# Last layer: attention output computed feature-major with values stationary in 32-column strips, and the row totals by a product with ones

## The diff under test

The product of probabilities and values is turned round. The values (32 columns of a head) are stationary and the transposed probabilities (128 columns) are moving, and the four heads of a half write to four strips of 32 partitions of one bank, so that the output comes out with features on partitions. A second product of the same form, with a block of ones in place of the values, writes each row total to all 32 partitions of its head's strip; VectorE inverts that whole bank (128x512) and scales with it. The output is no longer transposed. The low half of the output is made by GpSimd instead of VectorE. The value bias is folded into the output bias in the first layer by one small product. Queries, keys and values are made in the score banks, the tokens of a group are transposed one turn earlier and in the score banks too, and the order of the work in a turn changes on all engines.

```diff
@@ build
-        c.v_aug = sb("v_aug", [128, GB, H, HD + 1])
+        c.ones = sb("ones", [128, HD])
+        c.v = sb("v", [128, GB, D])
@@ layer0, once
+            for k in range(C):
+                last = pe.matmul(pW[0][:, 0:D], bv_wide[:, k, :], straight_raw[3][:, k, :], start=(k == 0),
+                                 stop=(k == C - 1))
...
+            dve.tensor_tensor(c.bias3[:], pW[0][:, 0:D], c.bias3[:], ALU.add).then_inc(bias3_ready, 1)
@@ layer3, TensorE
-            def turn_outputs(U):
-                pe.wait_ge(o_ready, (U + 1) * UB)
-                for k in range(C):
-                    for b in range(UB):
-                        last = pe.transpose(pT[1][:, (k * UB + b) * N:(k * UB + b) * N + N],
-                                            o[:, b, k * 128:k * 128 + 128], c.ident[:])
-                last.then_inc(ot_ready, 1)
...
-            def attend(g, e, b):
+            def attend(g, e):
                 U = 2 * g + e
-                for r in range(HR):
-                    if b == 0:
-                        pe.wait_ge(probT_ready, U * HR + r + 1)
-                    for k in range(C):
-                        at, m = (k * HR + r) * (HD + 1), b * C + k
-                        last = pe.matmul(pJ[b][:, at:at + HD + 1], probT[:, r, m * N:m * N + N],
-                                         c.v_aug[:, e * UB + b, k * HR + r, :], start=True, stop=True)
+                pe.wait_ge(v_taken, g * 2 + 1 + e)
+                pe.wait_ge(probT_ready, U * HR + HR)
+                need(pe, o_ready, U)
+                for b in range(UB):
+                    for k in range(C):
+                        at, m = (k * UB + b) * N, b * C + k
+                        for r in range(HR):
+                            head = (k * HR + r) * HD
+                            last = pe.matmul(pO[r * HD:r * HD + HD, at:at + N],
+                                             c.v[:, e * UB + b, head:head + HD], probT[:, r, m * N:m * N + N],
+                                             start=True, stop=True)
                 last.then_inc(pv_ready, 1)
+
+            def sum_probabilities(U):
+                for b in range(UB):
+                    for k in range(C):
+                        at, m = (k * UB + b) * N, b * C + k
+                        for r in range(HR):
+                            last = pe.matmul(pT[0][r * HD:r * HD + HD, at:at + N], c.ones[:],
+                                             probT[:, r, m * N:m * N + N], start=True, stop=True)
+                last.then_inc(summed, 1)
...
             def probabilities(U, p, heads):
                 for r in heads:
                     pe.wait_ge(prob_ready, U * HR + r + 1)
+                    if r == 0:
+                        need(pe, spread_ready, U)
...
             def turn(g, e):
-                if later:
-                    turn_outputs(U - 1)
...
+                probabilities(U, e, (0, 1))
+                if nxt:
+                    scores(*nxt)
+                probabilities(U, e, (2, 3))
+                if not isinstance(g, int) or U > 0:
+                    project_outputs(U - 1)
+                pe.wait_ge(probT_ready, U * HR + HR)
+                sum_probabilities(U)
+                attend(g, e)
+                if e == 0 and exists(g + 1):
+                    queries_and_keys(g + 1)
+                elif exists(g + 1):
+                    values(g + 1)
+                    if exists(g + 2):
+                        turn_tokens(g + 2)
...
+            scores(0, 0)
+            turn_tokens(1)
@@ layer3, ScalarE
             def take_outputs(U):
-                act.wait_ge(ot_ready, U + 1)
-                for k in range(C):
-                    act.activation(oT[0][:, k, :], pT[1][:, k * UB * N:(k + 1) * UB * N], ACT.Identity,
-                                   bias=c.bv[:, k:k + 1]).then_inc(oT_hi_ready, 1)
+                act.wait_ge(o_ready, U + 1)
+                need(act, w_ready, U)
+                act.activation(flat(oT[0][:]), o[:], ACT.Copy).then_inc(oT_hi_ready, 1)
@@ layer3, GpSimd
+            def low_outputs(U):
+                pool.wait_ge(oT_hi_ready, U + 1)
+                need(pool, w_ready, U)
+                pool.tensor_tensor(flat(oT[1][:]), o[:], flat(oT[0][:]).bitcast(F32), ALU.subtract
+                                   ).then_inc(oT_lo_ready, 1)
@@ layer3, VectorE
-            def outputs(U, graphs):
-                for b in graphs:
-                    heads = pJ[b][:, 0:H * (HD + 1)].rearrange("p (h d) -> p h d", d=HD + 1)
-                    dve.wait_ge(pv_ready, U * UB + b + 1)
-                    dve.reciprocal(rtotal[:, b, :].unsqueeze(2), heads[:, :, HD:HD + 1]).then_inc(rtotal_ready, 1)
-                    dve.wait_ge(rtotal_ready, U * UB + b + 1)
-                    need(dve, ot_ready, U)
-                    dve.tensor_tensor(o[:, b, :].rearrange("p (h d) -> p h d", d=HD), heads[:, :, 0:HD],
-                                      bcast(rtotal[:, b, :], HD), ALU.mult).then_inc(o_ready, 1)
...
+            def invert_totals(U):
+                dve.wait_ge(summed, U + 1)
+                need(dve, o_ready, U)
+                dve.reciprocal(spread[:], pT[0][:]).then_inc(spread_ready, 1)
+
+            def scale_outputs(U):
+                dve.wait_ge(pv_ready, U + 1)
+                dve.wait_ge(spread_ready, U + 1)
+                need(dve, oT_hi_ready, U)
+                need(dve, oT_lo_ready, U)
+                dve.tensor_tensor(o[:], pO[:], spread[:], ALU.mult).then_inc(o_ready, 1)
...
             def turn(g, e):
+                if nxt:
+                    mask(U + 1, 0)
+                    mask(U + 1, 1)
+                    maxima(U + 1, 0)
+                    maxima(U + 1, 1)
+                    mask(U + 1, 2)
+                if not isinstance(g, int) or U > 0:
+                    add_outputs(U - 1, (U - 1) * UB, g if e else g - 1)
+                if nxt:
+                    mask(U + 1, 3)
+                    maxima(U + 1, 2)
+                    maxima(U + 1, 3)
+                if e == 0 and exists(g + 2):
+                    norm(g + 2)
+                invert_totals(U)
+                scale_outputs(U)
+                if e and exists(g + 2):
+                    take_tokens(g + 2)
```

More of the change, by code:

```diff
@@ L128, in _ @@
             pool.memset(c.ident[:], 0.0).then_inc(cleared, 1)
+            pool.memset(c.ones[:], 1.0).then_inc(cleared, 1)
             pool.memset(c.eps[:], EPS).then_inc(cleared, 1)
@@ L245, in layer0 @@
         straight_raw = [sb(k, [128, C, D]) for k, _ in straight]
+        bv_wide = sb("bv_wide", [128, C, 128])
         biases = 4 + len(b_raw)
@@ L254, in layer0 @@
         (straight_landed, gated_landed, biases_landed, sums_ready, turned_ready, gated_hi, gated_lo, straight_hi,
[L255 removed]
+         straight_lo, biases_ready, last_bhw_ready, bv_wide_ready, bv_out_ready, bias3_ready) = map(sem, (
             'straight_landed', 'gated_landed', 'biases_landed', 'sums_ready', 'turned_ready', 'gated_hi', 'gated_lo',
[L257 removed]
+            'straight_hi', 'straight_lo', 'biases_ready', 'last_bhw_ready', 'bv_wide_ready', 'bv_out_ready',
+            'bias3_ready'))
         (normed, rows_ready, rows_taken, t_ready, hT_ready, s_ready, w_ready, hw_ready, bhw_ready, leak_ready, lrelu_ready, e_ready, top_ready,
@@ L373, in _ @@
             turn_weights((4,))
+            pe.wait_ge(straight_landed, len(straight) * 16)
+            pe.wait_ge(bv_wide_ready, C)
+            pe.wait_ge(gated_lo, 3)
+            for k in range(C):
+                last = pe.matmul(pW[0][:, 0:D], bv_wide[:, k, :], straight_raw[3][:, k, :], start=(k == 0),
+                                 stop=(k == C - 1))
+            last.then_inc(bv_out_ready, 1)
             pe.wait_ge(gth.h_ready, GB)
@@ L497, in _ @@
             act.mul(c.bq[:], b_raw['bq'][:], float(HD) ** -0.5).then_inc(biases_ready, 1)
+            for k in range(C):
+                act.activation(bv_wide[:, k, :], c.ident[:], ACT.Identity, scale=0.0, bias=c.bv[:, k:k + 1]
+                               ).then_inc(bv_wide_ready, 1)
             take_weights((4,))
@@ L664, in _ @@
             low_weights((4,))
+            dve.wait_ge(biases_landed, biases * 16)
+            dve.wait_ge(bv_out_ready, 1)
+            dve.tensor_tensor(c.bias3[:], pW[0][:, 0:D], c.bias3[:], ALU.add).then_inc(bias3_ready, 1)
 class Gated:
@@ L867, in take_value @@
 def take_value(act, c, bank, half):
-    return act.activation(c.v_aug[:, 2 * half:2 * half + 2, :, 0:HD].rearrange("p b h d -> p (b h) d"),
-                          bank[:].rearrange("p (m d) -> p m d", d=HD), ACT.Copy)
+    return act.activation(c.v[:, 2 * half:2 * half + 2, :].rearrange("p b d -> p (b d)"), bank[:], ACT.Copy)
 def layer2(nc, c, gat, att):
@@ L1242, in layer3 @@
     UB = GB // 2
+    M = UB * C
     with ExitStack() as ctx:
@@ L1248, in layer3 @@
         qT, kT = att.qT, att.kT
[L1249 to L1254, removed]
```

(261 more changed lines are left out.)

2 lines of the change are left out of this document (removed).

## The computation

```python
q = (x @ Wq + bq).reshape(b, n, H, HD)          # b, n, d = 64, 128, 256; H, HD = 8, 32
k = (x @ Wk + bk).reshape(b, n, H, HD)
v = (x @ Wv + bv).reshape(b, n, H, HD)
scores = jnp.einsum('bqhd,bkhd->bhqk', q, k) / jnp.sqrt(jnp.float32(HD))
scores = scores + (1.0 - adj)[None, None, :, :] * -1000000000.0
attn = jax.nn.softmax(scores, axis=-1)
out = jnp.einsum('bhqk,bkhd->bqhd', attn, v).reshape(b, n, d)
return out @ Wo + bo
```

## Where the time went without the edit

| | |
|---|---|
| median of 3 runs | 1602.9 us (1602.16 to 1604.1) |
| span of the profiled execution | 1600.6 us |
| TensorE busy (PE) | 1528.0 us, 95% |
| TensorE weight loads (PEld) | 1311.3 us, 82% |
| VectorE busy (DVE) | 1055.5 us, 66% |
| ScalarE busy (ACT) | 930.6 us, 58% |
| GpSimd busy (POOL) | 426.5 us, 27% |
| mean granted TensorE clock | 0.979 of full speed |

### Its profile

How to read it: one execution, slowest core, us unless ns; L and a number is a source line. 1 busy time by engine, 2 the same in 40 slices (tenths; PEclk the granted TensorE clock), 3 DMA queues, 4 the chain that set the end, 5 groups by cost and what they waited for, 6 DMA issues and landing times. The chain is left out here.

```text
span 1600.6 us, 27599 instructions
## 1 busy us (share of the span) xinstructions
PE 1528.0 (95%) x9557; PEld 1311.3 (82%) x9557; DVE 1055.5 (66%) x2076; ACT 930.6 (58%) x1732; POOL 426.5 (27%) x463
## 2 busy tenths in 40 slices
PE   5999879999999999999999999998999999999997
PEld 3666679788888888888888888887989889889887
DVE  3899989656757567575675756757556655655653
ACT  4888856556656565565655656554454555545543
POOL 2699968200001000010000100002233333333331
PEclk9999989999999999999999999998899999999998
DMA  9000000000000000000000000000000000000000
GB/s 307 11 1 0 0 1 0 1 1 1 1 0 0 0 0 0 0 0 0 0 0 0 0 0 0 1 0 1 14 14 20 20 13 20 20 13 20 20 13 27
DMA packets 23083, 21.59 MB, mean 13 GB/s; under 512 B 3328, under 2 KB 22144, under 8 KB 23040
## 3 DMA queue, kind: packets, MB, share of 16 engines
q1 hardware_dynamic: 23040, 21.05, 4.1%
HBM read 12.66 MB, written 8.39 MB: 13 GB/s over the span
## 5 line engine op out<-in xcount | busy, mean ns | idle before, releaser
L198 POOL TENSOR_TENSOR l_ve<-l_mv,eps 128x4 f32<-128x4 f32 x32 | 16.0, 500 | 778.5 <-DVE l_mv L190 778.5
L1484 POOL TENSOR_TENSOR l_logit<-l_logit,l_top 128x512 f32<-128x512 f32 x128 | 130.6, 1042 | 302.0 <-DVE l_top L1531 302.0
L1163 DVE TENSOR_TENSOR l_aT_lo<-l_pT,l_aT_hi 128x512 fp32r<-128x512 f32 x94 | 63.6, 690 | 123.9 <-ACT l_aT_hi L1078 123.9
L1461 ACT ACTIVATE l_probT<-l_pT 128x512 f32<-128x512 f32 x128 | 73.3, 598 | 120.3 <-PE l_pT L1367 120.2
L1378 PE MATMUL l_pJ<-v_aug,l_probT 128*128 128x33 f32 x1024 | 122.8, 276 | 0.0
L1378 PEld LDWEIGHTS l_pJ<-v_aug,l_probT 128*128 128x128 f32 x1024 | 122.7, 196 | 0.0
L1548 DVE SCALAR_TENSOR_TENSOR l_oT_lo<-l_pT,bv,l_oT_hi 128x256 fp32r<-128x256 f32 x64 | 28.0, 479 | 137.3 <-ACT l_oT_hi L1445 137.3
L1171 DVE TENSOR_TENSOR l_d<-l_hv,l_hT 128x1024 f32<-128x1024 f32 x48 | 58.9, 1227 | 75.3 <-ACT l_hv L1086 74.8
L1086 ACT ACTIVATE l_hv<-l_pH,bh 128x512 f32<-128x512 f32 x96 | 66.2, 690 | 68.7 <-PE l_pH L945 68.7
L1092 ACT ACTIVATE l_hT_hi<-l_hT 128x512 fp32r<-128x512 f32 x64 | 39.6, 633 | 103.3 <-DVE l_hT L1179 103.3
L985 PEld LDWEIGHTS l_pT<-adjT,l_nat 128*128 128x128 f32 x752 | 90.1, 192 | 5.3 <-issue 2.7
(11 more groups left out here) (252 smaller groups left out, 4617.7 us busy)
## 6 DMA issues: line engine op xcount, KB each, us to landing
x_stream<-in_x SPq DMA_DIRECT2D x16, 512.0 KB, 8.5
out<-x_stream SPq DMA_DIRECT2D x32, 256.0 KB, 2.1
l_raw_w<-in_L_gnn_w_w SPq DMA_DIRECT2D x3, 512.0 KB, 8.6
l_raw_u<-in_L_gnn_u_w SPq DMA_DIRECT2D x2, 256.0 KB, 8.9
a_bc<-in_L_gnn_a SPq DMA_DIRECT2D x1, 256.0 KB, 4.4
W<-in_L_gnn_W SPq DMA_DIRECT2D x1, 256.0 KB, 5.4
l_L_gnn_Wq<-in_L_gnn_Wq SPq DMA_DIRECT2D x1, 256.0 KB, 8.8
l_L_gnn_Wk<-in_L_gnn_Wk SPq DMA_DIRECT2D x1, 256.0 KB, 8.4
```

Source lines behind the costliest of these rows:

```text
L1163: dve.tensor_tensor(aT[1][:, k, :], pT[k][:], aT[0][:, k, :].bitcast(F32), ALU.subtract).then_inc(a_lo_ready, 1)
L1461: act.activation(probT[:, r, :], pT[r % 2][:], ACT.Copy).then_inc(probT_ready, 1)
L1484: pool.tensor_tensor(logit[:, r], logit[:, r], bcast(top[:, r], N), ALU.subtract).then_inc(shifted, 1)
```

## Timing with the edit

Slower: a run takes 0.6% more time than it did.

| | before | after |
|---|---|---|
| median | 1602.96 us (1602.16 to 1604.1, 4 runs) | 1611.95 us (1611.42 to 1612.23, 4 runs) |
| ratio to before | | 1.006, interval 1.0046 to 1.0073 |
| span of the profiled execution | 1600.6 us | 1610.0 us |
| mean granted TensorE clock | 0.979 | 0.962 |

What follows compares the result with a forecast made beforehand. VectorE, at about 24 us of 27 a group, was taken to cap the gain. From 1602.96 us, sixteen groups at 2.6 us gain 42 and about 8 is given back: 1569 us, range 1546 to 1605.

Steps and rivals of the forecast that it cites:

- TensorE sets the pace of the last layer: Last layer before the change: a group of four graphs takes 29.80 us, with TensorE busy 28.82 of it.
- The strip products: Last layer's attention products on TensorE: 128 in four column strips, about 50 ns each, 6.4 us, gaining 1.9 us a group.
- The rival: Attention products on TensorE: strips don't overlap, 128 at 116 ns take 14.8 us instead of 8.3, 1705 us; slower had 0.23.
- The inverse of 512 elements: VectorE's reciprocal of the totals, twice a group: 5 to 9.5 ns an element, 2.7 to 5 us, say 3.9.
- VectorE caps the gain: Last layer: VectorE comes to about 24 us of 27 a group; the next turn's first transposes wait for its inverse.
- The new order drops a chain: Last layer: without the chain from outputs through transposes to projection, TensorE saves some 0.7 us of idle time a group.
- Ahead of the loop and at the end: Outside the middle groups: end inverse in the open, two more token transposes ahead and folded bias give back about 8 us.

## Review

### Why the prediction was wrong

The prediction was 1569 us, about 34 us faster; measured were 1612 us, 9 us slower. The main cause: the new order closes a chain of waits through VectorE's inverse of a whole bank and ScalarE's fixed order, 30.72 us long for a group of four graphs, where a group had taken 29.80 before at TensorE's pace. With one line of ScalarE's order moved, so that the rounding of the output stands behind the keys, values and tokens, the same change took 1534.0 us, 4.3% faster than before.

- *TensorE sets the pace of the last layer.* It did before the change: busy 28.82 of 29.80 us a group. After it no longer did: busy 25.44 of 30.72, and with the product of the totals made twice (1.47 us more TensorE work a group) a group still took 30.75 us.
- *The strip products cost about 50 ns each, against 116 ns for the old form, and give 1.9 us a group.* The direction held and the size was too small: 28 ns each, 128 of them 3.6 us instead of 7.4 for the old products and 0.9 for the dropped transposes, which gives 4.7 us. TensorE's busy time of a group bears this out where the clock is 1.00 before and after: 28.82 us before, 23.82 with the change and ScalarE's order moved. The rival, strips that run one after another at 116 ns and end at 1705 us (1707 by its own figures), did not occur.
- *The inverse of 512 elements takes 2.7 to 5 us, say 3.9.* It took 3.35 us. VectorE was put at about 24 us a group and was busy 22.68.
- *VectorE caps the gain at about 27 us a group, because the next turn's first transposes wait for the inverse.* This is the step that failed. The wait that it named is there but short: TensorE stood idle 0.54 us before the first transposes of one turn and 0.79 us before those of the other. It left out the longer one: the scores after the transposes waited for what ScalarE had queued behind the output that is scaled with the inverse. VectorE stood idle for 8.04 us of a group while the results that it waited for were held up behind its own: 22.68 busy and 8.04 idle make the 30.72. The prediction added up VectorE's work and left some 3 us for waits; with ScalarE's order changed that is what the waits became, 3.23 us, and the group took 25.80.
- *The new order drops a chain and saves 0.7 us of TensorE's idle time.* It dropped the chain through the output's transposes and made a worse one: TensorE's idle time went from 1.0 to 5.3 us a group. In the first turn the granted clock also fell after this idle time, to a mean of 0.70 over the next 5.65 us; the output projection ran at the 1.2 GHz level and VectorE waited 1.56 us for it. With ScalarE's order changed the clock stayed at 1.00 and this wait was gone; what the clock costs by itself no run separates.
- *Ahead of the loop and at the end about 8 us are given back.* The middle groups explain the outcome without it: twelve group lengths took 12.5 us more, the beginning and the end together about 3 us less than before.

That the inverse lies on the chain was shown by itself: with a copy of the same bank in its place, 0.68 us for 3.35, the kernel took 1531.8 us and a group 25.87. And the four normalisations that the change placed just before the inverse were on it too: moved to the start of the turn, where they fill a part of VectorE's idle time, they made the kernel 1585.2 us. The gains are not to be added: the moved rounding and the copy each bring a group, at 25.8 to 25.9 us, within some 2 us of TensorE's own 24. What the kernel takes with several of these edits together was not tried.

### What to carry to other kernels

When a change shortens the engine that sets the pace, add up the next engine's work and then follow its longest operation round once: what consumes its result, what stands behind that consumer in the same engine's program order, and whether that leads back to it. An engine's busy time is a bound only if its waits are for others; a wait behind its own result makes the length of the loop the period. In a fixed order, put what the next round needs ahead of what only finishes this one.

### What the runs showed of the hardware

Four column strips overlap almost fully. Before the change, 128-row `F32` products with 256 moving columns came every 213 ns at a granted clock of 1.00 (products, and ten weight loads in 2.13 us, in the first layer's timeline):

```profile
59.02 3.72 PE L314 MATMUL l_pW<-W,l_hT 128*128 128x256 f32 x16
59.99 2.13 PEld L314 LDWEIGHTS l_pW<-W,l_hT 128*128 128x128 f32 x10
```

With 128 moving columns half of that, 107 ns, is an estimate for one strip alone; four strips in turn took 28 ns each, 3.8 times less. The Trainium skill, TensorEngine Tiling (Array Packing), section Theoretical Speedup, gives up to 4 times for a small dimension of at most 32; the trace agrees, with 3.8 by that estimate.

A VectorE `RECIPROCAL` takes 3347 ns for 512 elements a partition, against 679 ns for a copy of the same bank: (3347 - 679) / 512 = 5.2 ns an element above the copy.

The four `TENSOR_SCALAR` operations of the normalisation take 1.38 us with GpSimd idle and 2.46 us where GpSimd subtracts maxima during 1.66 us of them. The Trainium skill, SBUF — State Buffer, section SBUF: two separate sides, says that VectorE in its modes that use two ports and GpSimd take turns on one pair of ports and don't share it. The two durations agree with that; no run here separates it from another cause.
